# The first tile of a decoder layer: x and weights loaded and split in K halves, with reordered splits, scores and constant products

### Which function is being tuned?

```python
x = _layernorm(x + _L0_attn_ref(x, Wq, Wkv, Wo))            # x: (32, 256, 256) f32
x = _layernorm(x + _L0_xattn_ref(x, ctx_1024, ...))
x = _layernorm(x + _L0_ffn_ref(x, Wq, routers, ...))

def _L0_attn_ref(h, Wq, Wkv, Wo):                           # L=32, B=256, D=256
    q = (h @ Wq).reshape(L, B, 16, 64)
    k, v = jnp.split(h @ Wkv, 2, axis=-1)
    score = jnp.einsum('ibnd,jbnd->ijbn', q, k) * scale
    prob = jax.nn.softmax(score, axis=1)
    vec = jnp.einsum('ijbn,jbnd->ibnd', prob, v).reshape(L, B, 1024)
    return vec @ Wo
```

### Which lines change?

The first load of x and of the first weight chunk are each issued as two K halves; each half is split by itself, and the first piece's six matmuls wait for their operands one after another. The weight splits, formerly one per four pieces and two behind the scores, are now all made before the sixteenth piece is emptied. The x split of block 1 moves ahead of the last four evacuations, and its subtraction from GpSimd to VectorE. The first value half of tile 0 comes ahead of its scores. Seven matmuls of constant ones, whose product is not used, are put at the head of TensorE's list.

```diff
@@ -209,7 +211,8 @@
                 def by_rows(w):
                     return w.rearrange("(k p) e -> p k e", p=P)
 
-                load_x(0)
+                sp.dma_start(x_cols[:, 0, :], xT[0:P, 0:TOK]).then_inc(half_in[0], 16)
+                sp.dma_start(x_cols[:, 1, :], xT[P:2 * P, 0:TOK]).then_inc(x_in, 16)
                 for n in range(1, NCH):
                     if n == 6:
                         load_x(1)
@@ -269,10 +272,10 @@
                     if q >= QK * NBLK:
                         return
                     s, c = divmod(q, QK)
-                    if c == 0:
+                    if c == 0 and s > 0:
                         pe.wait_ge(xhi_done, s + 1)
                         pe.wait_ge(xlo_done, s + 1)
-                    if s == 0 and c % 4 == 0:
+                    if s == 0 and c % 4 == 0 and c > 0:
                         pe.wait_ge(w_lo_done, c // 4 + 1)
                     x_hi, x_lo = xT_hi[s % 2], xT_lo[s % 2]
                     j, cols = c // HC, slice((c % HC) * P, (c % HC + 1) * P)
@@ -280,9 +283,32 @@
                     m = 0
                     for k in range(KT):
                         for w, t in ((w_hi, x_hi), (w_hi, x_lo), (w_lo, x_hi)):
+                            if q == 0:
+                                first_ready(m)
                             ins = pe.matmul(dst[:], w[:, j, k, cols], t[:, k, :], start=(m == 0), stop=(m == 5))
                             m += 1
                     ins.then_inc(proj_done, 1)
+
+                def first_ready(m):
+                    if m == 0:
+                        pe.wait_ge(xhi_half, 1)
+                        pe.wait_ge(whi_half, 1)
+                    elif m == 1:
+                        pe.wait_ge(xlo_half, 1)
+                    elif m == 2:
+                        pe.wait_ge(wlo_half, 1)
+                    elif m == 3:
+                        pe.wait_ge(xhi_done, 1)
+                        pe.wait_ge(w_hi_done, 1)
+                    elif m == 4:
+                        pe.wait_ge(xlo_done, 1)
+                    else:
+                        pe.wait_ge(w_lo_done, 1)
+
+                def warm(n):
+                    pe.wait_ge(s_pool, POOL_ONES)
+                    for _ in range(n):
+                        pe.matmul(score_ps[:, 0, 0:P], cst["ones"][:], cst["ones"][:], start=True, stop=True)
 
                 def project_v(T, h):
                     if T >= NT:
@@ -375,11 +401,12 @@
                                             stop=(half == 1))
                     ins.then_inc(fused, 1)
 
+                warm(7)
                 for q in range(QK):
                     project_qk(q)
+                project_v(0, 0)
                 scores(0)
-                for h in range(2):
-                    project_v(0, h)
+                project_v(0, 1)
                 for q in range(QK, QK + 2):
                     project_qk(q)
                 for T in range(NT):
@@ -447,20 +474,24 @@
                     act.wait_ge(w_in[n], 16)
                     act.activation(chunk(n)[2], chunk(n)[1], ACT.Copy).then_inc(w_hi_done, 1)
 
-                act.dma_start(chunk(0)[1], chunk(0)[0]).then_inc(w_in[0], 16)
-                xhi(0)
-                weights_hi(0)
+                act.dma_start(chunk(0)[1][:, 0, :], chunk(0)[0][:, 0, :]).then_inc(half_in[1], 16)
+                act.dma_start(chunk(0)[1][:, 1, :], chunk(0)[0][:, 1, :]).then_inc(w_in[0], 16)
+                act.wait_ge(half_in[0], 16)
+                act.activation(xT_hi[0][:, 0, :], x_cols[:, 0, :], ACT.Copy).then_inc(xhi_half, 1)
+                act.wait_ge(x_in, 16)
+                act.activation(xT_hi[0][:, 1, :], x_cols[:, 1, :], ACT.Copy).then_inc(xhi_done, 1)
+                act.wait_ge(w_in[0], 16)
+                act.activation(chunk(0)[2][:, 1, :], chunk(0)[1][:, 1, :], ACT.Copy).then_inc(w_hi_done, 1)
                 for n in range(4):
-                    weights_hi(n + 1)
+                    if n == 3:
+                        xhi(1)
+                    for c in ((1,), (2, 3), (4, 5), (6, 7))[n]:
+                        weights_hi(c)
                     for q in range(4 * n, 4 * n + 4):
                         qk_out(q)
-                weights_hi(5)
+                v_out(0, 0)
                 exp(0)
-                xhi(1)
-                v_out(0, 0)
                 v_out(0, 1)
-                weights_hi(6)
-                weights_hi(7)
                 for q in range(QK, QK + 2):
                     qk_out(q)
                 def context_hi(T):
@@ -572,20 +603,30 @@
                     dve.tensor_tensor(chunk(n)[3], chunk(n)[1], f(chunk(n)[2]), ALU.subtract).then_inc(w_lo_done, 1)
 
                 dve.memset(probT[:], 0.0)
+                dve.wait_ge(half_in[1], 16)
+                dve.tensor_copy(chunk(0)[2][:, 0, :], chunk(0)[1][:, 0, :]).then_inc(whi_half, 1)
+                dve.wait_ge(xhi_half, 1)
+                dve.tensor_tensor(xT_lo[0][:, 0, :], x_cols[:, 0, :], f(xT_hi[0][:, 0, :]), ALU.subtract).then_inc(xlo_half, 1)
+                dve.wait_ge(whi_half, 1)
+                dve.tensor_tensor(chunk(0)[3][:, 0, :], chunk(0)[1][:, 0, :], f(chunk(0)[2][:, 0, :]), ALU.subtract)\
+                    .then_inc(wlo_half, 1)
                 dve.wait_ge(xhi_done, 1)
-                dve.tensor_tensor(xT_lo[0][:], x_cols[:], f(xT_hi[0][:]), ALU.subtract).then_inc(xlo_done, 1)
-                weights_lo(0)
+                dve.tensor_tensor(xT_lo[0][:, 1, :], x_cols[:, 1, :], f(xT_hi[0][:, 1, :]), ALU.subtract).then_inc(xlo_done, 1)
+                dve.wait_ge(w_hi_done, 1)
+                dve.tensor_tensor(chunk(0)[3][:, 1, :], chunk(0)[1][:, 1, :], f(chunk(0)[2][:, 1, :]), ALU.subtract)\
+                    .then_inc(w_lo_done, 1)
                 for n in range(4):
-                    weights_lo(n + 1)
+                    if n == 3:
+                        dve.wait_ge(xhi_done, 2)
+                        dve.tensor_tensor(xT_lo[1][:], x_cols[:], f(xT_hi[1][:]), ALU.subtract).then_inc(xlo_done, 1)
+                    for c in ((1,), (2, 3), (4, 5), (6, 7))[n]:
+                        weights_lo(c)
                     for q in range(4 * n, 4 * n + 4):
                         qk_out(q)
-                weights_lo(5)
+                v_out(0, 0)
                 centre(0)
                 inverse_sum(0)
-                v_out(0, 0)
                 v_out(0, 1)
-                weights_lo(6)
-                weights_lo(7)
                 for q in range(QK, QK + 2):
                     qk_out(q)
                 def context_lo(T):
@@ -690,7 +731,6 @@
                 chain(pool.memset(neg_half[:], -0.5))
                 chain(pool.memset(cst["ones"][:], 1.0))
                 chain(pool.memset(cst["bias_raw"][:], 0.0))
-                xlo(1)
                 divide(0)
                 for T in range(NT):
                     if T % BT == BT - 1 and T // BT + 2 < NBLK:
```

More of the change, by code:

```diff
@@ L168, in attention @@
         rstd_done, y_done = sem("rstd_done"), sem("y_done")
+        half_in = [sem("x_half_in"), sem("w_half_in")]
+        xhi_half, whi_half, xlo_half, wlo_half = sem("xhi_half"), sem("whi_half"), sem("xlo_half"), sem("wlo_half")
         zeroed, small_in, big_in = sem("zeroed"), sem("small_in"), sem("big_in")
@@ L172, in attention @@
         leaf_in, leaf_sd_done = sem("leaf_in"), sem("leaf_sd_done")
-        POOL_START = 5
+        POOL_START, POOL_ONES = 5, 4
         w_cq, b_cq, w_c, b_c, w_q, b_q, b_l, Wout_b = small
```

### Where does the old version spend its time?

How to read it: one execution, slowest core, us unless ns; L and a number is a source line. 1 busy time by engine, 2 the same in 40 slices (tenths; PEclk the granted TensorE clock), 3 DMA queues, 4 the chain that set the end, 5 groups by cost and what they waited for, 6 DMA issues and landing times. The chain is left out here.

```text
span 1316.8 us, 44420 instructions
## 1 busy us (share of the span) xinstructions
PE 1268.0 (96%) x19156; PEld 1119.3 (85%) x19156; DVE 938.0 (71%) x2159; ACT 578.3 (44%) x1180; POOL 433.8 (33%) x419
## 2 busy tenths in 40 slices
PE   7899999999999999999999999996799999999995
PEld 5788888888888888888888888885799999999995
DVE  3566666666666666666666666685499999999996
ACT  3333323323233222332223323221588888888882
POOL 0121212111021110211202102110368777777785
PEclk9999999999999999999999999998799999999998
DMA  5001111110110101101011010012111222212111
GB/s 183 18 20 42 36 49 35 26 35 18 43 34 24 37 18 43 34 22 40 18 42 35 19 42 18 26 43 59 31 33 57 63 64 64 64 64 64 64 37 45
DMA packets 57513, 56.16 MB, mean 43 GB/s; under 512 B 9283, under 2 KB 51686, under 8 KB 57318
## 3 DMA queue, kind: packets, MB, share of 16 engines
q1 hardware_dynamic: 57046, 52.80, 13.5%
q10 hardware_dynamic: 272, 0.52, 0.1%
HBM read 36.51 MB, written 16.78 MB: 40 GB/s over the span
## 5 line engine op out<-in xcount | busy, mean ns | idle before, releaser
L655 POOL TENSOR_TENSOR prob<-prob,rowinv 128x512 f32<-128x512 f32 x64 | 67.3, 1052 | 477.1 <-DVE rowinv L537 477.1
L283 PE MATMUL proj_ps<-xT_hi,w_hi 128*128 128x512 f32 x512 | 208.5, 407 | 11.0 <-DVE w_lo L572 9.7
L544 DVE STREAM_TRANSPOSE probT<-prob 32x512 f32<-32x512 f32 x256 | 180.0, 703 | 40.3 <-POOL prob L655 37.7
L283 PE MATMUL proj_ps<-xT_hi,w_lo 128*128 128x512 f32 x512 | 201.1, 393 | 0.0
L283 PE MATMUL proj_ps<-xT_lo,w_hi 128*128 128x512 f32 x512 | 200.3, 391 | 0.0
L347 PE MATMUL o_ps<-wo_hi,vecT_hi 128*128 128x256 f32 x512 | 143.3, 280 | 2.8 <-DVE vecT_lo L593 2.8
L347 PE MATMUL o_ps<-wo_hi,vecT_lo 128*128 128x256 f32 x512 | 143.1, 279 | 0.0
L347 PE MATMUL o_ps<-wo_lo,vecT_hi 128*128 128x256 f32 x512 | 142.8, 279 | 0.0
L444 ACT ACTIVATE prob<-prob 128x512 f32<-128x512 f32 x64 | 40.4, 632 | 222.5 <-DVE prob L528 222.5
L523 DVE TENSOR_REDUCE rowmax<-score_ps 128x16 f32<-128x512 f32 x64 | 44.3, 692 | 110.2 <-PE score_ps L316 110.1
L283 PEld LDWEIGHTS proj_ps<-xT_hi,w_hi 128*128 128x128 f32 x512 | 96.6, 189 | 30.5 <-issue 11.8
(11 more groups left out here) (161 smaller groups left out, 3337.6 us busy)
## 6 DMA issues: line engine op xcount, KB each, us to landing
x_cols<-in_xT_dram SPq DMA_DIRECT2D x16, 512.0 KB, 4.2
x_res<-in_x_rows_dram SPq DMA_DIRECT2D x64, 128.0 KB, 2.1
y_rows<-y_nat SPq DMA_DIRECT2D x256, 32.0 KB, 1.6
c_nat<-y_rows SPq DMA_DIRECT2D x32, 256.0 KB, 2.7
out_dram<-y SPq DMA_DIRECT2D x64, 128.0 KB, 1.8
cqT<-in_ctxT_dram SPq DMA_DIRECT2D x32, 77.0 KB, 2.4
q_nat<-in_ctx_dram SPq DMA_DIRECT2D x32, 77.0 KB
qT<-in_L_attn_Wkv_dram SPq DMA_DIRECT2D x2, 512.0 KB, 8.7
```

The lines of the kernel that those rows point to most:

```text
L283: ins = pe.matmul(dst[:], w[:, j, k, cols], t[:, k, :], start=(m == 0), stop=(m == 5))
L544: ins = dve.transpose(probT[b * L:(b + 1) * L, :, (b % 2) * L:(b % 2 + 1) * L], prob[b * L:(b + 1) * L, :, :])
L655: pool.tensor_tensor(prob[:], prob[:], rowinv[:].unsqueeze(2).broadcast_to([P, NH, L]), ALU.mult).then_inc(prob_done, 1)
```

### How long did it take before?

| | before |
|---|---|
| median of 3 runs | 1318.89 us (1317.93 to 1320.04) |
| profiled execution, its time | 1318.59 us |
| profiled execution, its span | 1316.8 us |
| TensorE (PE) busy | 1268.0 us, 96% |
| VectorE (DVE) busy | 938.0 us, 71% |
| ScalarE (ACT) busy | 578.3 us, 44% |
| GpSimd (POOL) busy | 433.8 us, 33% |
| TensorE before its first matmul | 9.7 us, ended by the VectorE weight split |
| granted clock, 35 to 40 us and 40 to 45 us | 0.92 and 0.74 of full speed |

### What was predicted before the run?

The prediction took TensorE to bound the attention stage, so time saved before or between matmuls reaches the end. Its terms: 3.8 + 1.7 + 2.3 = 7.8 us, from 1318.9 to 1311.1 us, range 1308.0 to 1314.5 us.

### What happened to the run time?

New time over old: 0.9952, so close to no change.

| | before | after |
|---|---|---|
| median of 6 runs | 1319.40 us | 1313.42 us |
| profiled execution, its time | 1318.59 us | 1312.08 us |
| profiled execution, its span | 1316.8 us | 1310.3 us |
| ratio of the times, 95% interval | | 0.9952 (0.9941 to 0.9962) |

The kernel became 6.0 us faster. One of the six executions after took 2435 us, and why is not known; the ratio leaves it out, the other five lie between 1312.08 and 1313.93 us, and their median alone is 1313.31 us.

A forecast was written before the change was run, and what follows sets the result against it.

The forecast's parts named there:

- the two terms of the start: First 45 us: first operands in halves, 3.8 us less, and the clock rising earlier through constant products, 1.7 us likeliest.
- the middle: From block 0's last projection (33.95 us) to the second block's first product (44.36 us): net 2.3 us less.
- Starting in halves: Start of kernel: first matmul near 5.3 us, first projection ending near 8.4 instead of 12.2 us, 3.8 us less.
- Clock: First 13 matmuls cost 2.7 us at the lower level; constant products may raise the clock earlier, 1.7 us likeliest.
- the hole inside the scores: TensorE's wait of about 2.1 us inside the first scores, which was expected to stay probably.
- the last wait: Before the second block's first product: TensorE's wait for GpSimd's late x split, taken away by the early split, about 1.2 us.
- 0.5 us of cost: Two weight splits and the x split standing ahead of the last evacuations, costing perhaps 0.5 us.
- The wait for the last keys: TensorE's wait after the last projection, which the first value half would cover; no size of its own.

### Why was the prediction right, and where it missed?

The forecast was 1311.1 us, in a range from 1308.0 to 1314.5 us; measured were 1313.42 us against 1319.40 us before. Direction and range held, and the two terms of the start were right. That the sum of 7.8 us came so near the 6.0 us measured is in part luck: one term, the middle, was 2.2 us too small, and one was missing, 3.6 us that are given back later, and the two errors work against each other. By an estimate from these numbers, the loss alone, with the middle as forecast, would have given 1314.7 us, just outside the range.

**The main cause.** The kernel is faster because TensorE, which is busy for 96% of the span, starts its real work 4.23 us earlier, at a clock that is up sooner, and no longer stands idle or slow around the first scores: its list is 10.1 us ahead at tile 1. Each of the two parts shortens the kernel alone: with only the start changed (halves and constant products) it took 1315.78 us, with only the middle changed (splits, x split and value half reordered) 1314.89 us, against 1319 us before. From those 10.1 us, 2.66 us are lost again in two later holes, idle times of TensorE that end on no semaphore, which the constant products put into the scores of tiles 4 and 60.

**Starting in halves: right.** The forecast was a first matmul near 5.3 us and the second piece at 8.4 us instead of 12.2 us, 3.8 us less. Measured were 5.43 and 8.24 us, 4.12 us less than the 12.36 us before. Without the constant products the second piece starts at 8.67 us, so 3.7 us come from the halves and 0.4 us already from the clock.

**Clock: right at its place, and worth nothing in the end.** The forecast was 1.7 us from constant products that bring the clock up sooner. Without them the fourteenth matmul comes 1.81 us later (11.66 against 9.86 us). The Trainium skill, "TensorE: Matmul & The Clock Gate", section "Part 1: The HAM clock gate", has the unused engine at the low level and activity releasing it; the trace agrees, as the granted clock rose at 6.5 us with the products and at 11.9 us without them. But the kernel without them took 1312.59 us, no longer than the changed one. The products' instructions cost later what they had won: at tile 1 the changed kernel is 2.54 us ahead of it, at tile 60 it is level.

**The middle: the step that was mis-sized.** The forecast was a net of 2.3 us, with the hole inside the scores staying; of its parts only 1.2 us for the last wait and 0.5 us of cost were given, and 1.6 us stood for the rest without a sum. The wait for the last keys had no number of its own; the trace has it ahead of the scores, 0.78 us, ended by ScalarE's evacuation of the keys, and apart from it 2.06 us inside the scores, ended by no semaphore. Between the last matmul of block 0 and the first product of block 1 the kernel lost 5.56 us, from 10.41 to 4.85 us. These are the hole (2.06 us), the wait for the last keys (0.78 us), the wait for the next x (1.15 us), and the value halves, whose 12 matmuls took about 4.6 us at a clock partly low and now take about 3.1 us (1.5 us). The hole had been taken for a thing that stays with the scores. The traces show it with a late packet of instructions: in the kernel before, the first packet started near 36 us in two profiles, and the hole stood behind product 125 both times, ending 2.4 us after the packet's start. With only the middle reordered the first packet started at 30.6 us, with only the start changed at 22.7 us, and there was no hole. With only the start changed the hole's time was not won, though: TensorE waited 3.37 us for the next x instead, which the early split in the change does away with. Against this gain, the last matmul of block 0 (number 96) had lost 1.03 us of the lead since matmul 14, where 0.5 us were forecast, and at another place: the grouped weight splits keep VectorE from emptying its bank ahead of the eighth piece (0.55 us idle), and only small waits stand ahead of the last evacuations. The net is 4.5 us.

**Missing: what is given back later.** The forecast put this at nothing and let all of the lead reach the end. TensorE stands still for 1.15 us inside the scores of tile 4 and 1.08 us inside those of tile 60, and the lead falls by 1.35 and 1.31 us. The cause was shown in two ways. With nine constant products instead of seven both holes moved by exactly the four records that these add (behind product 120 instead of 124, and 118 instead of 122). With two products of 512 columns instead of the seven, about as long but only 4 matmul records instead of 14, both holes vanished and the kernel took 1310.85 us. Each packet of TensorE's instructions feeds about 126 pairs of load and matmul. One tile's scores are 128 such pairs and pass in 1.3 us, while from the start of a packet to the first product behind the hole it took 2.6 us at tile 4 (86.84 to 89.46 us) and 2.9 us at tile 60. The reading that fits the six holes at these two tiles (three kernels) and their absence from the others is this: when the border between two packets falls just before the end of the scores, TensorE runs dry; when it falls some records behind it, the long matmuls after the scores cover the rest of that time. The place of the hole is shown by the two runs; this last step is inferred from it.

The Trainium skill, "Runtime: NRT & Kernel Launch", section "Instruction fetch mechanics", says that instructions come in blocks of 16 KiB (256 instructions), the next one fetched while the present one runs, and that this is mostly hidden. The packets agree: 16 KB, 252 recorded instructions each. "Mostly hidden" agrees as well: of the 152 packets in the changed kernel only two have idle time of 0.3 us or more on no semaphore behind them. But those two are not small, 1.15 and 1.08 us, and both lie in the scores, where a block's worth of instructions is run through in 1.3 us.

**What stays open.** Why the first packet comes so late in the kernel before, and at 32.9 us in the kernel without products, wasn't found; in those with products it starts at 22.7 to 24.7 us. Which of the three things in the middle (earlier weight splits, earlier x split, value half ahead of the scores) took the first hole away was not run apart. The last part of the loss is located but not explained: at tile 60 the changed kernel leads by 7.43 us, near 950 us in the second stage by 8.0 us, and at the end by 6.52 us. One piece of it, 1.1 us, lies near 1237 us, where TensorE waits 0.85 us for ScalarE's output. The kernels without products, with nine and with two wide ones show that wait too; those with only the start or only the middle changed do not. The rest, about 0.5 us, lies in the last 10 us, where the low clock comes before the last twelve products (from 1300.1 us) and in the kernel before only behind the seventh of them (from 1308.9 us).

### What carries over to other kernels?

Idle time at the head of a list that TensorE works through without holes becomes a lead that lasts until the next wait (with only the start changed, 5.4 us held over 82 matmuls, and 3.1 us reached the end): load and split the first operands in halves, and order the list so that a product with ready operands covers an evacuation. Follow the same piece of work through both traces, not only the ends of them; a lead of 10.1 us that ends as 6.5 us has lost it in places that can be named. When a burst of small matmuls shows a hole that ends on no semaphore, compare its place with the instruction queue's packets, and remember that every extra instruction moves the borders for the whole program. Few long products moved them least here; that their 4 records put both borders behind the scores is this kernel's case, and another count has to be looked at in its own trace.

### What did the runs show of the hardware?

- Ten matmul records ahead of the program decide on 2.7 us 80 and 850 us later. A hole without a semaphore appeared in the scores of tiles 4 and 60 in the three kernels with 14 or 18 extra records (0.68 to 1.15 us each), and at neither tile in the four traces of kernels with none or in the one with 4 (no hole of 0.4 us or more there). Three of those four and the one with 4 have a hole at tile 61 instead (0.39 to 0.74 us).
- A float32 product of 128 x 128 on 128 columns shows as two records and takes 0.43 us from start to start at the low clock (nine take 0.85 us more than seven); two of 512 columns took 3.75 us.
- The clock fell from 2.4 to 1.2 GHz behind the hole of the first scores (39.2 to 42.6 us before), but not behind holes of up to 1.15 us inside later scores, where the granted clock stayed at the upper level.
